# Turning the score maxima with one instruction and sixteen transfers a batch, and a new order of scores, maxima and values

**Profiler page.** How to read it: one execution, slowest core, us unless ns; L and a number is a source line. 1 busy time by engine, 2 the same in 40 slices (tenths; PEclk the granted TensorE clock), 3 DMA queues, 4 the chain that set the end, 5 groups by cost and what they waited for, 6 DMA issues and landing times.

```text
span 332.2 us, 9138 instructions
## 1 busy us (share of the span) xinstructions
PE 303.8 (91%) x3810; PEld 199.2 (60%) x3810; DVE 246.8 (74%) x586; ACT 174.2 (52%) x322; POOL 43.9 (13%) x67
## 2 busy tenths in 40 slices
PE   0799999999999997899978999998999999998996
PEld 0376687878888886796435455555555534444454
DVE  5964477787878769687998955577888856889662
ACT  1148966474757572665532654443655564726440
POOL 4000031010101010104000053893000000000000
PEclk9999999999999999999999999999999999999999
DMA  6990000000000000000000000000000000000002
GB/s 196 333 360 27 2 4 3 2 4 2 5 2 4 2 2 2 4 3 3 2 0 0 3 0 1 2 0 4 1 3 4 1 4 1 2 0 0 12 22 95
DMA packets 7136, 9.27 MB, mean 28 GB/s; under 512 B 1221, under 2 KB 5957, under 8 KB 7097
## 3 DMA queue, kind: packets, MB, share of 16 engines
q1 hardware_dynamic: 7096, 8.70, 8.0%
HBM read 7.59 MB, written 1.05 MB: 26 GB/s over the span
## 4 chain that ended last, share of the span: by engine, by line
PE 64%; DVE 20%; ACT 10%; issue 4%; DMA 1%; SPq 0%; DVEq 0%; ACTq 0%
PE bank L399 10%; PE bank L666 8%; PE bank L556 7%; PE bank L648 6%; PE bank L568 5%; PE bank L678 5%; PE bank L608 4%; PE bank L431 3%; PE bank L344 2%; PE bank L697 2%; ACT scratch L836 2%; PE bank L390 2%; PE bank L358 2%; PE bank L469 2%; DVE scratch L1320 2%
## 5 line engine op out<-in xcount | busy, mean ns | idle before, releaser
L1395 DVE TENSOR_REDUCE nmx<-bank 128x4 f32<-128x1024 f32 x32 | 37.6, 1213 | 13.9 <-PE bank L648 13.7
L1002 ACT ACTIVATE scratch<-bank 128x512 f32<-128x512 f32 x64 | 33.6, 599 | 24.1 <-PE bank L666 24.1
L556 PE MATMUL bank<-xnT,W 128*128 128x512 f16 (+1 forms) x192 | 43.9, 380 | 2.4 <-DVE scratch L1320 1.7
L556 PEld LDWEIGHTS bank<-xnT,W 128*128 128x128 f16 (+1 forms) x192 | 18.1, 100 | 26.1 <-issue 6.2
L399 PE MATMUL bank<-xnT,Wq 128*128 128x128 f32 x256 | 31.8, 279 | 2.0 <-DVE scratch L1236 2.0
L399 PEld LDWEIGHTS bank<-xnT,Wk 128*128 128x128 f32 x256 | 30.9, 196 | 3.1 <-ACT scratch L863 1.8
L399 PE MATMUL bank<-xnT,Wk 128*128 128x128 f32 x256 | 32.0, 280 | 0.7 <-ACT scratch L863 0.7
L666 PE MATMUL bank<-region 32*128 32x512 f32 x128 | 31.8, 631 | 0.8 <-ACT region L976 0.8
L399 PEld LDWEIGHTS bank<-xnT,Wq 128*128 128x128 f32 x256 | 30.0, 192 | 4.0 <-DVE scratch L1236 3.5
L927 ACT ACTIVATE scratch<-bank 128x512 f32<-128x512 f32 (+1 forms) x24 | 14.3, 594 | 27.0 <-PE bank L556 27.0
L568 PE MATMUL bank<-W,region 128*128 128x256 f16 x192 | 25.0, 273 | 2.3 <-DVE Xe L1333 1.6
(11 more groups left out here) (152 smaller groups left out, 536.2 us busy)
## 6 DMA issues: line engine op xcount, KB each, us to landing
Wk<-in_wk SPq DMA_DIRECT2D x1, 1024.0 KB, 7.2
Wq<-in_wq SPq DMA_DIRECT2D x1, 1024.0 KB, 7.3
out<-Xe SPq DMA_DIRECT2D x8, 128.0 KB, 1.7
region<-in_w1t SPq DMA_DIRECT2D x1, 704.0 KB, 8.5
region<-in_w2t SPq DMA_DIRECT2D x1, 704.0 KB, 9.4
region<-in_w3t SPq DMA_DIRECT2D x1, 640.0 KB, 9.1
Xe<-in_x SPq DMA_DIRECT2D x4, 128.0 KB, 2.2
Xe<-in_x SPq DMA_DIRECT2D x1, 512.0 KB, 4.2
```

Source lines behind the costliest of these rows:

```text
L556: last = nc.tensor.matmul(bank[0:r, up_bank(g) + j, :], w[:, k, m * P:m * P + r], xp[:, k, c * HT:(c + 1) * HT], start=(k == 0 and part == ...
L1002: nc.scalar.activation(prob[:, u % SLOTS, s % 2, :], bank[:, SCORE_BANKS[s], :], ACT.Exp, scale=HD ** -0.5).then_inc(sems["prob_in"], 1)
L1395: nc.vector.tensor_reduce(to[:, 2 * pair:2 * pair + 2, half, :], bank[:, b0:b0 + 2, :].rearrange("p j (i k) -> p j i k", i=2), AX_X, ALU.m ...
```

**Starting point.**

| | us |
|---|---|
| time, median of 3 runs (lowest to highest) | 333.7 (333.69 to 334.25) |
| profiled execution, its own time | 334.0 |
| its span from first to last instruction | 332.2 |
| TensorE (PE) matmuls busy | 303.8 (91%) |
| VectorE (DVE) busy | 246.8 (74%) |
| ScalarE (ACT) busy | 174.2 (52%) |
| granted TensorE clock, share of full speed | 0.999 |

**Task.**

```python
def _L0_attn_b_ref(x, wq, wk, wv, wo):        # called on layernorm(x); bs = 4, S = 256
    q = (x @ wq).reshape(bs, S, 16, 16)
    k = (x @ wk).reshape(bs, S, 8, 16)
    v = (x @ wv).reshape(bs, S, 8, 16)
    q, k = _apply_rope(q, cos, sin), _apply_rope(k, cos, sin)
    ...                                        # keys and values serve two query heads each
    scores = jnp.einsum('bhsd,bhtd->bhst', q, k_e) * inv_sqrt_d
    scores = scores + final_mask
    probs = jax.nn.softmax(scores, axis=-1)
    out = jnp.einsum('bhst,bhtd->bhsd', probs, v_e)
    return out.reshape(bs, S, 256) @ wo

x = x + _L0_attn_a_ref(_layernorm(x), ...)
x = x + _L0_ffn_ref(_layernorm(x), ...)
x = x + _L0_attn_b_ref(_layernorm(x), ...)
x = x + _L0_ffn_ref(_layernorm(x), ...)
```

**Patch.** The tile `nmT` becomes 128 partitions by 8 by 32, and one 32x32 block transposition of 128x32 takes the place of four of 32x32. The maxima of the four quarters of a token tile now lie on four different groups of 32 partitions, so a batch takes 16 DMAs of 1 KB in place of 4 of 4 KB, and the scores wait for all 16. In groups 0 to 4 the row pairs stand one by one between the scores, and both halves of the values stand together behind the sixth score. In groups 5 to 7 the first half of the values stands behind the fourth score, and the scores use six banks; the last group's turn of the normalised tokens moves behind its scores and its output projection.

```diff
-        nmT = sb("nmT", [VT, NTOK])
+        nmT = sb("nmT", [P, NT, VT])
...
-        OUT_BANK = (0, 0, 3, 0)
+        OUT_BANK = (0, 0, 6, 0)
...
-        SCORE_BANKS += [(5, 6, 4, 2, 3)[s % 5] for s in range(GS8 * (GROUPS - ROW_GROUPS))]
+        SCORE_BANKS += [(5, 6, 4, 1, 2, 3)[s % 6] for s in range(GS8 * (GROUPS - ROW_GROUPS))]
 
         LAST_IN_OUT = max(s for s in range(2 * UNITS) if SCORE_BANKS[s] == OUT_BANK[2])
+        LAST_IN_TURN = max(s for s in range(2 * UNITS) if SCORE_BANKS[s] in (0, 1))
...
             for b in range(B):
                 sp.wait_ge(sems["nmT_in"], TT * (b + 1))
-                for j in range(4):
-                    sp.dma_start(qT[j * VT + HD:j * VT + HD + 1, :, b * T:(b + 1) * T],
-                                 nmT[j * QB:(j + 1) * QB, b * T:(b + 1) * T]).then_inc(sems[f"row_parts{b}"], 16)
+                for r in range(QB):
+                    to = qT[HD::VT, r, b * T:(b + 1) * T].rearrange("p (t k x) -> p t k x", t=TT, x=VT)
+                    for k in range(4):
+                        sp.dma_start(to[:, :, k, :], nmT[k * VT + r:k * VT + QH:QB, b * TT:(b + 1) * TT, :]).then_inc(
+                            sems[f"row_parts{b}"], 16)
...
-                pe.wait_ge(sems[f"row_parts{b}"], 4 * 16)
+                pe.wait_ge(sems[f"row_parts{b}"], 4 * QB * 16)
...
                     score(GS8 * w + k)
                     if rows:
                         if k == 2:
-                            for p in rows[0:2]:
-                                row_pair(p)
+                            row_pair(rows[0])
+                        if k == 4:
+                            row_pair(rows[1])
                         if k == 5 and w:
                             values(w - 1, 0)
+                            values(w - 1, 1)
                         if k == 7:
-                            for p in rows[2:]:
-                                row_pair(p)
-                            if w:
-                                values(w - 1, 1)
+                            row_pair(rows[2])
+                            row_pair(rows[3])
                     else:
-                        if k == 4:
+                        if k == 3:
                             values(w - 1, 0)
                         if k == 7:
                             values(w - 1, 1)
-                            if w == GROUPS - 1:
-                                pe.wait_ge(sems["res_in3"], TT * 2)
-                                turn(4, 0, 0, "xT_ps4")
                             project_o(OUT_GROUPS[w])
+            pe.wait_ge(sems["res_in3"], TT * 2)
+            pe.wait_ge(sems["prob_in"], LAST_IN_TURN + 1)
+            turn(4, 0, 0, "xT_ps4")
...
             def turned_max(t):
                 dve.wait_ge(sems["max_in"], 4 * (t + 1))
-                for k in range(4):
-                    last = nc.vector.transpose(nmT[:, t * P + k * VT:t * P + (k + 1) * VT],
-                                               nmx[k * VT:(k + 1) * VT, t, :])
-                last.then_inc(sems["nmT_in"], 1)
+                nc.vector.transpose(nmT[:, t, :], nmx[:, t, :]).then_inc(sems["nmT_in"], 1)
```

**Predicted.** TensorE and VectorE were taken to bound the kernel together. Batch starts late by up to 19 us, group gains included, less 1 us from the last groups, were summed as about 17 us slower, 351 us; predicted 350, range 338 to 357.

**Effect.** The edit cost 9.3% of the run time.

| | before | changed |
|---|---|---|
| time, median (lowest to highest), us | 333.98 (333.69 to 334.74) | 365.06 (364.07 to 365.94) |
| ratio to before, 95% interval | | 1.0926 (1.0891 to 1.0961) |
| span of the profiled execution, us | 332.2 | 364.2 |
| granted TensorE clock, share of full speed | 0.999 | 0.939 |

A forecast was written before the change was run, and what follows sets the result against it.

The forecast's parts named there:

- Issue cost and waits: SyncE's queue before each batch's first score: sixteen transfers take 9 to 10 us to issue, so TensorE waits about 5 us.
- The delays add up: Batches 0 to 3: next maxima are made behind this batch's scores, so starts slip about 5, 10, 14.5 and 19 us.
- The clock: TensorE's work behind the waits: the prediction names no clock loss and gives it no size.
- The gain of the new order: Groups with row pairs: one transposition and finer order save 0.85 us each, 3 to 4 us over five; last groups 1 us.
- The rival to the other side: SyncE's queue: smaller transfers issue in under 0.3 us each, stay hidden, kernel takes 330 us; chance of faster 0.07.

**Why the prediction named the right wait and missed its price.**

The main cause of the measured outcome is the number of transfers issued one after the other by one engine. Sixteen a batch took 9.1 to 9.6 us to issue, where four took about 2.5, and TensorE, which works in order, stood still for 19.7 us in all before the first scores of the four batches. With four transfers put back and the new order kept, the kernel took 331.28 us instead of 365.06; with only half of the sixteen issued it took 333.45. The second part of the cause is TensorE's clock: behind each wait it ran at 1.2 GHz, and with matmuls put into the waits, and all sixteen transfers issued as before, the kernel took 353.61 us.

- **Issue cost and waits (right, a little too large).** The prediction took 0.64 us an issue from the four transfers of before, though the new ones are a quarter as large, and a landing of 1.6 us. It had the maxima arrive 11.3 us after they are turned and got about 5 us of wait a batch. Measured were 0.57 us an issue (0.53 and 0.04 between), a landing of 1.58 us from the start of the last issue, 10.3 us from the turn to the last landing of batch 0 (223.35 to 233.70), and waits of 5.1, 5.1, 5.3 and 4.2 us. A transfer of 1 KB cost SyncE nearly what one of 4 KB did (0.53 against 0.57 us). The page "DMA: Bandwidth & Descriptors" of the Trainium skill, section "Issuing engines are not separate DMA queues", calls the time that a sequencer takes to initiate a DMA usually small relative to the DMA itself. Here one issue took 0.53 us, a third of the 1.58 us from issue to landing, and sixteen in a row took 9.1 us; the measurement decides.
- **The delays add up (right).** The maxima of the next batch are made behind the scores of this one, so each wait shifts all that follows. Predicted starts of the batches were later by 5, 10, 14.5 and 19 us. With the waits filled, so that the clock stayed up for the first three batches, those were later by 4.3, 8.6 and 13.2 us; the fourth, behind a fall of the clock and behind added matmuls that outlasted its wait by 3.2 us, by 21.1. In the forecast's own sum the 19 us less 1 us that the last groups give back are 18, where it wrote 17.
- **The clock (the step that failed).** The sum had 17 us, and all of it was counted at full clock: the clock was a term put at nothing, without a reason. In the kernel before the granted clock had been 0.999, but TensorE had no such waits there. Here it stood still for 4.2 to 5.3 us at a time and lost its clock each time. Measured starts were later by 4.3, 11.5, 21.2 and 30.3 us: the first is under the forecast, and from the second on each batch carries the slow work of the one before. Filling the waits took 11.5 us off, to 353.61 us, which lies inside the range of 338 to 357. An estimate comes out near that: of the 44 us at half clock 7.7 lie inside the waits, where TensorE has nothing to do, and 6.8 are left in the kernel with filled waits; half of the other 30 us is 15, against 11.5 us and the 3.2 us that the added matmuls cost before the fourth batch. The page "TensorE: Matmul & The Clock Gate" of the Trainium skill, section "HAM oscillation — how this bites in real kernels", tells of a kernel in which every wait for a transfer drops TensorE to half rate, so that each tile starts cold; this trace agrees, with a clock of 0.50 behind all four waits.
- **The gain of the new order (right in sign, too large).** The prediction took 0.85 us a group, which over five groups is 4.25 us and not the 3 to 4 that it wrote, and 1 us more in the last groups. With the new order and the four transfers and transpositions of before, a group went from 7.87 to 7.40 us, 3.5 us were gained by the start of the sixth group, what follows gave 0.4 us of that back, and by the medians of all runs the whole gain was 2.7 us. This miss and the delay that was put 1 us a batch too high pull opposite ways, so that the rest of the sum comes out as near as it does partly by luck. Under the waits even the 2.7 us were lost: with the transfers alone, in the old order, the kernel took 360.24 us, less than with both. There TensorE waited for 17.0 us in place of 19.7 and spent 27 us at half clock in place of 44; why was not tried.
- **The rival to the other side (did not come).** It was that small transfers issue in under 0.3 us each, so that the queue stays hidden and the kernel takes 330 us. They took 0.53 us each.

In time: the new order takes 2.7 us off (333.99 to 331.28), the sixteen transfers with their waits filled, and what half clock was left, put 22.3 us on (331.28 to 353.61), and the half clock that filling the waits takes away another 11.5 us (353.61 to 365.06).

**What to carry to other kernels.**

Count the issues that lie between a result and its reader, and price each at the issue time that the trace shows: here 1 KB cost 0.53 us and 4 KB 0.57. Saving 0.63 us of VectorE on each of a batch's two token tiles by cutting each transfer into four is a bad trade where the one queue then needs 6.7 us more a batch. When a prediction puts TensorE into a wait as long as these, of 4 to 5 us, price the work behind the wait at half clock too (here 6 to 11.5 us of it), and read the granted clock by stretches rather than its mean. Two changes that were made together are to be timed apart: here the order alone gained, at 0.9957 of before, though only in the runs whose clock stayed at 1.0.

**What had not been expected of the hardware.**

The clock also fell where TensorE was never idle for long. With matmuls in the waits it fell at 282.9 us, in the first group without row pairs, after a stretch in which PE counted as busy for 10.0 of 10.9 us. TensorE's timeline there (L674 are the scores, L686 the products with the values):

```profile
280.41 1.58 PE L674 MATMUL bank<-region 32*128 32x512 f32 x4
282.25 1.46 PE L674 MATMUL bank<-region 32*128 32x512 f32 x2 [0.26 <-DVE nmx L1403]
283.63 1.94 PE L686 MATMUL bank<-scratch,vo 128*32 128x512 f32 x8
285.50 2.09 PE L674 MATMUL bank<-region 32*128 32x512 f32 x8
```

Around the fall six records of scores are spread over 3.3 us (280.41 to 283.71), with one idle time of 0.26 us, ended by VectorE. Eight records of scores then take 2.09 us, where they take 1.14 at full clock. With half of the transfers the profiled execution had the same fall in the same group, at 268 us, while seven of its ten runs had a mean clock of 1.0. With the new order alone the profiled execution kept its clock there, though TensorE stood idle for 0.51 and 0.38 us. But four of that kernel's ten runs had a mean clock of 0.99, by estimate (1 - 0.99) x 332 / 0.5 = about 7 us at half clock, and lost its gain; where it fell in them is not shown. So this fall comes and goes from run to run of one kernel, and what lets it happen was not tried.

Nor had the prediction reckoned with added work that pays for itself: the kernel with five more matmuls a batch was 11.5 us faster than the one without.
